# A two-layer transformer tower with routed experts: earlier row loads, a later clearing of scratch, reordered shared work, and wider narrow products

**Profile.** The page is one execution under the profiler, slowest core; times in us unless marked ns, Lnnn a source line. Parts: engine busy times, 40 slices in busy tenths (PEclk is TensorE's granted clock), DMA queues, the critical chain, the costliest instruction groups (busy, mean ns, idle before and its releaser), DMA issues. The chain is left out here.

```text
span 1046.2 us, 17391 instructions
## 1 busy us (share of the span) xinstructions
PE 855.8 (82%) x6398; PEld 613.2 (59%) x6398; DVE 553.1 (53%) x1626; ACT 363.0 (35%) x1000; POOL 194.1 (19%) x238
## 2 busy tenths in 40 slices
PE   5778988979889879888798898886756987878792
PEld 4546756747767667567476675652546744545481
DVE  1336576565676655766666766546332434333333
ACT  0324415415334244154153341431312334444440
POOL 2001212212213122222130131221310000000025
PEclk8669999998999989999999999897878899999997
DMA  9920000010000010000100000202710211111113
GB/s 372 379 75 16 2 1 11 1 40 1 2 11 1 2 40 2 7 5 1 40 1 2 10 1 1 71 1 77 294 63 1 75 31 41 31 40 31 41 41 104
DMA packets 24966, 51.32 MB, mean 49 GB/s; under 512 B 3936, under 2 KB 20896, under 8 KB 23344
## 3 DMA queue, kind: packets, MB, share of 16 engines
q1 hardware_dynamic: 20896, 44.10, 11.7%
q0 software_dynamic: 3840, 4.49, 1.6%
q10 hardware_dynamic: 144, 1.57, 0.4%
HBM read 34.20 MB, written 15.93 MB: 48 GB/s over the span
## 5 line engine op out<-in xcount | busy, mean ns | idle before, releaser
L473 PE MATMUL ps<-arena,xT 128*119 128x256 f32 (+4 forms) x360 | 89.9, 375 | 25.1 <-ACT xT L820 14.6
L1510 PE MATMUL ps<-arena,xsT 128*128 x192 | 91.4, 599 | 0.0
L473 PEld LDWEIGHTS ps<-arena,xT 128*119 128x119 f32 (+1 forms) x360 | 57.2, 196 | 47.5 <-ACT xT L820 15.5
L590 PE MATMUL ps<-arena,xT 128*119 128x512 f32 (+1 forms) x160 | 84.4, 655 | 0.2 <-DVE area L1234 0.2
L1017 POOL TENSOR_TENSOR rstd<-ve,roots 119x1 f32<-119x1 f32 (+1 forms) x60 | 35.1, 585 | 257.9 <-DVE ve L1102 257.6
L1636 POOL DMA_INDIRECT token_rows<-expert_out,posu x20 | 22.5, 1123 | 235.6 <-DMA expert_out<-y 229.8
L1181 DVE TENSOR_REDUCE mxh<-ps 119x4 f32<-119x476 f32 (+1 forms) x80 | 45.6, 604 | 38.7 <-PE ps L544 25.7
L820 ACT ACTIVATE xT<-ps 128x238 f32<-128x238 f32 x70 | 25.7, 368 | 114.5 <-PE ps L464 114.5
L857 ACT ACTIVATE area<-ps,mxh 119x119 f32<-119x119 f32 (+1 forms) x160 | 40.0, 355 | 51.7 <-DVE mxh L1181 51.7
L1694 DVE COPY xsT<-ps 128x256 f32<-128x256 f32 x24 | 10.2, 424 | 88.0 <-PE ps L1503 88.0
L857 ACT ACTIVATE arena<-ps,mxh 119x119 f32<-119x119 f32 x160 | 42.8, 388 | 38.2 <-DVE mxh L1181 38.2
(11 more groups left out here) (324 smaller groups left out, 1918.9 us busy)
## 6 DMA issues: line engine op xcount, KB each, us to landing
arena<-in_experts SPq DMA_DIRECT2D x8, 1536.0 KB, 9.9
expert_rows<-zeros SPq DMA_DIRECT2D x8, 1152.0 KB, 12.1
arena<-in_l SPq DMA_DIRECT2D x1, 3882.0 KB, 27.5
arena<-in_patches SPq DMA_DIRECT2D x10, 357.0 KB, 4.2
xs<-expert_rows SPq DMA_DIRECT2D x24, 128.0 KB, 2.0
expert_out<-y SPq DMA_DIRECT2D x24, 128.0 KB, 1.7
arena<-in_l SPq DMA_DIRECT2D x1, 2789.0 KB, 12.9
arena<-in_l0f SPq DMA_DIRECT2D x1, 2700.0 KB, 18.8
```

What stands on the lines that cost most here:

```text
L473: last = mm(PS[u][:tk, bank, 0:n], xT[u][:, (at + c) * TOK:(at + c) * TOK + tk], w[:, c * n:(c + 1) * n], start=(c == 0), stop=(c == KC - 1))
L590: last = mm(PS[u][:tk, 1 + j % 3, :], xT[u][:, c * TOK:c * TOK + tk], C["w_exp0"][:, c * NE0 * E + j * 512:c * NE0 * E + (j + 1) * 512], s ...
L1510: last = mm(PS[u][:, 1 + p, :], xsT[u][:, c * 128:(c + 1) * 128], view(arena[:], e_at + (p * KC + c) * FF, [1, FF]), start=(c == 0), stop= ...
```

**Timings so far.**

| what | value |
|---|---|
| profiled execution, its own time | 1048.07 us |
| span of its core | 1046.2 us |
| PE busy / DVE / ACT / POOL | 855.8 / 553.1 / 363.0 / 194.1 us |
| granted TensorE clock, mean | 0.919 of full |
| 705 to 725 us: PE busy, granted clock | 12.78 us, 0.84 |
| 725 to 745 us: PE busy, granted clock | 14.39 us, 0.61 |
| 765 to 785 us: PE busy, granted clock | 10.06 us, 0.66 |
| 785 to 805 us: PE busy, granted clock | 14.21 us, 0.84 |
| 110 to 700 us: PE busy, granted clock | 516.46 us, 0.95 |
| 850 to 1002 us: granted clock | 0.97 to 1.00 |
| 700 to 830 us: PE waits at L794 (shared down product) for VectorE | 6.7 + 5.8 us, 4 times |
| 0 to 110 us: PE waits at L464 for the transfer of layer 0's constants | 2.7 us, once |
| last output tile's store issued / last gather's landing ends | 1008.27 / 1041.66 us |
| gathers by GpSimd (L1636) | 20, some 1.41 us apart |

**Computes.**

```python
h = tok(x)                                  # 64 sequences: 16 patches x 768 -> 256, plus a class token: 17 x 256
h = h + attn0(ln(h))                        # 16 heads of 16, full softmax
h = h + ffn0(ln(h))                         # rope, causal attention, layer norm,
                                            # gate to top 2 of 8 linear experts 256 -> 256, layer norm
h = h + attn1(ln(h))                        # gated linear attention: 4 memories (top 2 routed, capacity 9)
                                            # and a shared one; 4 heads; rms norm, silu gate, w_o
def ffn1(x):                                # x: 1088 tokens x 256, all float32
    scores = softmax(x @ Wr)                # 8 experts
    w, idx = top_k(scores, 2); w = w / w.sum(-1)
    g = silu(x @ Wg[e]); u = x @ Wu[e]      # 256 -> 512
    out = sum over the two chosen e of w * ((g * u) @ Wd[e])   # 512 -> 256
    return out + (silu(x @ Sg) * (x @ Su)) @ Sd                # shared expert
h = h + ffn1(ln(h))
```

**Patch.** Six things are changed. (1) Row tiles have four buffers, and the load of tile j+4 is issued ahead of the store of j. (2) The clearing of the expert regions waits for the transfers of the late constants. (3) PLACES for the last group's back, route and the shared parts are new numbers, so that the parts of the shared tiles stand among those of the last group on each engine. (4) In the shared tiles TensorE computes the gate product of tile n before the down product of n-1. (5) Products with 4, 8 or 64 columns are computed 96 columns wide. The columns over are written beside the result, and norm_w and w_r trade places in their pack. (6) Gathers are counted by four groups and not by two, and VectorE weighs the first four groups one tile later.

```diff
+FILL_G = 96
+AHEAD = 4
...
-        "back_last": (-237.6, -130.5, -71.1, 124.3, 242.7, ..., 618.5, 629.4),
-        "route_last": (629.5, 629.5, 629.5),
-        "shared": (558.1, 600.5, 633.9, 672.9, 679.8, 679.8, 801.8, 826.4, 842.4, 847, 850.4, 880.6),
+        "back_last": (0.7, 1.8, 4.2, 6, 7.7, 9.5, ..., 37.4, 38.5),
+        "route_last": (43.5, 44.6, 47.8),
+        "shared": (-8, -4.6, -1.2, 8.2, 9.1, 15.9, 25.3, 26.2, 33, 42.4, 43.3, 53.2),
...                                            (PE's; those of ACT, POOL and DVE likewise)
             sp.wait_ge(pool_ready, 1)
+            sp.wait_ge(landed["late"], 32)
             for e in range(NE1):
                 sp.dma_start(xs_d[e * REGION:...], zeros...).then_inc(cleared, 16)
...
+            def gate_product(u, tk, w, n, at=0):
+                for c in range(KC):
+                    last = mm(PS[u][:tk, 0, 0:FILL_G], xT[u][:, (at + c) * TOK:(at + c) * TOK + tk],
+                              view(C[w], c * n, [1, FILL_G]), start=(c == 0), stop=(c == KC - 1))
+                return last
...
-                rows_product(u, tk, 0, C["w_gate0"], NE0).then_inc(gate["f"], 1)
+                gate_product(u, tk, "w_gate0", NE0).then_inc(gate["f"], 1)
...
-                rows_product(u, tk, 0, C["w_gate1"], MEM).then_inc(gate["b"], 1)
+                gate_product(u, tk, "w_gate1", MEM).then_inc(gate["b"], 1)
...
-                rows_product(u, tk, 0, C["w_r"], NE1, at=2).then_inc(gate["b"], 1)
+                gate_product(u, tk, "w_r", NE1, at=2).then_inc(gate["b"], 1)
...                                            (w_k's and o_mem's 64 columns: n = min(FILL_G, what is left of the row))
+                yield
+                gated(0)
+                yield
+                upped(0)
+                for n in range(1, TAIL_TILES):
+                    yield
+                    gated(n)
+                    yield
+                    downed(n - 1)
+                    yield
+                    upped(n)
+                yield
+                downed(TAIL_TILES - 1)
...
         def load(j):
-            if j >= 2:
-                sp.wait_ge(r_turned, j - 1)
+            if j >= AHEAD:
+                sp.wait_ge(r_turned, j - AHEAD + 1)
             at = sp.value_load(tru[0:1, j:j + 1], ...)
-            sp.dma_start(xs[j % 2][:], ...).then_inc(row_landed[j % 2], 16)
+            sp.dma_start(xs[j % AHEAD][:], ...).then_inc(row_landed[j % AHEAD], 16)
...
-        load(0)
-        load(1)
+        for j in range(AHEAD):
+            load(j)
         for j in range(TILES):
-            if j + 2 < TILES:
-                load(j + 2)
+            if j + AHEAD < TILES:
+                load(j + AHEAD)
             store(j)
...
-            while weighed < GROUPS and (t == ALL - 1 or weighed < 2 * (t - END)):
+            while weighed < GROUPS and (t == ALL - 1 or weighed < 4 * (t - END - 1)):
```

More of the change, by code:

```diff
@@ L91 @@
            ("iota64", SLOT), ("window_m", MCOLS), ("window_s", DALL - DM), ("hsel", H1),
-           ("bmask9", 3 * SEQS), ("bmask17", SEQS), ("w_o", KC * E), ("norm_w", E), ("w_r", KC * NE1)],
+           ("bmask9", 3 * SEQS), ("bmask17", SEQS), ("w_o", KC * E), ("w_r", KC * NE1), ("norm_w", E)],
 }
@@ L131 @@
         "route_mid": (288.9, 299.7, 404.5),
-        "back_last": (-237.6, -130.5, -71.1, 124.3, 242.7, 263.9, 271.3, 277.2, 277.3, 277.5, 277.5, 297.4, 297.4, 330.2,
-                      365.2, 395.3, 397.8, 416, 422.7, 431.5, 464.5, 518.6, 539.7, 545, 618.5, 629.4),
-        "route_last": (629.5, 629.5, 629.5),
-        "shared": (558.1, 600.5, 633.9, 672.9, 679.8, 679.8, 801.8, 826.4, 842.4, 847, 850.4, 880.6),
+        "back_last": (0.7, 1.8, 4.2, 6, 7.7, 9.5, 10.4, 11.8, 14.4, 17.2, 18.3, 20.6, 21.2, 21.9, 22.6, 23.2, 24, 25.7, 27,
+                      27.7, 28.4, 29.1, 29.9, 32.5, 37.4, 38.5),
+        "route_last": (43.5, 44.6, 47.8),
+        "shared": (-8, -4.6, -1.2, 8.2, 9.1, 15.9, 25.3, 26.2, 33, 42.4, 43.3, 53.2),
     },
@@ L151 @@
         "route_mid": (109.2, 123.7),
[L152 to L155, removed]
+        "back_last": (1.4, 3.3, 4.5, 6.2, 8, 8.4, 10.2, 10.7, 11.3, 17.4, 18.2, 19.8, 21.4, 22.4, 22.9, 23.4, 24.4, 31.8,
+                      38.1),
+        "route_last": (44.2, 46.2),
+        "shared": (-6.2, 1, 1.9, 18.1, 19, 35.2, 36.1, 51.4),
     },
@@ L166 @@
         "route_mid": (39.7,),
-        "back_last": (-402.1, -396.8, -383.2, -335.4, -309.3, -231.1, -204, -176.4, -142.8, 60.2),
-        "route_last": (60.3,),
+        "back_last": (9.4, 10.1, 18.2, 22.9, 23.8, 24.5, 25.4, 26.4, 35.5, 42.2),
+        "route_last": (49.9,),
         "shared": (),
@@ L185 @@
         "route_mid": (574.4, 579.6, 761.9),
[L186 to L189, removed]
+        "back_last": (0, 2.7, 3.6, 8.1, 9.7, 10.7, 14.6, 19.9, 22.4, 24.4, 27.2, 30.1, 34, 35.5, 40.5, 42.8),
+        "route_last": (45.5, 46.4, 48.5),
+        "shared": (-3.5, 2.8, 12.7, 13.6, 19.9, 29.8, 30.7, 37, 46.9, 47.8, 49.6, 56.8),
     },
@@ L657, in back @@
                     for c in range(KC):
-                        last = mm(PS[u][:, 1, 256 + m * SLOT:256 + (m + 1) * SLOT], C["wk"][:, (c * MEM + m) * 128:(c * MEM + m + 1) * 128],
-                                  xg[u][:, c * 256 + m * SLOT:c * 256 + (m + 1) * SLOT], start=(c == 0), stop=(c == KC - 1))
+                        n = min(FILL_G, (MEM - m) * SLOT)
+                        last = mm(PS[u][:, 1, 256 + m * SLOT:256 + m * SLOT + n], C["wk"][:, (c * MEM + m) * 128:(c * MEM + m + 1) * 128],
+                                  xg[u][:, c * 256 + m * SLOT:c * 256 + m * SLOT + n], start=(c == 0), stop=(c == KC - 1))
                 last.then_inc(qm_prod, 1)
@@ L730, in back @@
                     for hd in range(H1):
-                        last = mm(PS[u][:, 1, mp * E + hd * DV:mp * E + (hd + 1) * DV], AbM[u][:, (mp * H1 + hd) * 128:(mp * H1 + hd + 1) * 128],
-                                  vM[u][:, mp * E + hd * DV:mp * E + (hd + 1) * DV], start=True, stop=True)
+                        n = min(FILL_G, E - hd * DV)
+                        last = mm(PS[u][:, 1, mp * E + hd * DV:mp * E + hd * DV + n], AbM[u][:, (mp * H1 + hd) * 128:(mp * H1 + hd + 1) * 128],
+                                  vM[u][:, mp * E + hd * DV:mp * E + hd * DV + n], start=True, stop=True)
                 last.then_inc(om_prod, 1)
@@ L766, in shared, with gated @@
                 w_up = lambda p, c, f: arena[:, (p * KC + c) * FF + f * 128:(p * KC + c) * FF + (f + 1) * 128]
-                for n in range(TAIL_TILES):
-                    g_bank = 3 * (n % 2)
-                    yield
+                def gated(n):
                     if n == 0:
@@ L777, in shared, with upped @@
                         for c in range(KC):
-                            last = mm(PS[0][:, g_bank, f * TOK:(f + 1) * TOK], w_up(0, c, f),
+                            last = mm(PS[0][:, 3 * (n % 2), f * TOK:(f + 1) * TOK], w_up(0, c, f),
                                       xT_all[:, (c * GROUPS + n) * TOK:(c * GROUPS + n + 1) * TOK], start=(c == 0), stop=(c == KC - 1))
                     last.then_inc(sh_gated, 1)
-                    yield
+                def upped(n):
                     if n >= 1:
@@ L788, in shared, with downed @@
                     last.then_inc(sh_upped, 1)
-                    yield
+                def downed(n):
                     pe.wait_ge(sh_inner, n + 1)
@@ L1429, in expert_phase @@
     steps_, trf, tru = sb("row_steps", [128, TILES * NE1]), sb("tile_row_f", [128, TILES]), sb("tile_row_u", [128, TILES], mybir.dt.int32)
-    xs, xsT, eg, hm, hmT, y = ([sb(f"{n}{u}", [128, w]) for u in (0, 1)]
-                               for n, w in (("xs", E), ("xsT", E), ("ex", FF), ("hm2", FF), ("hmT2", FF), ("y", E)))
+    xs = [sb(f"xs{n}", [128, E]) for n in range(AHEAD)]
+    xsT, eg, hm, hmT, y = ([sb(f"{n}{u}", [128, w]) for u in (0, 1)]
+                               for n, w in (("xsT", E), ("ex", FF), ("hm2", FF), ("hmT2", FF), ("y", E)))
     tables = sem("tables")
-    row_landed, y_stored = [sem(f"row_landed{u}") for u in (0, 1)], [sem(f"y_stored{u}") for u in (0, 1)]
+    row_landed, y_stored = [sem(f"row_landed{n}") for n in range(AHEAD)], [sem(f"y_stored{u}") for u in (0, 1)]
     (r_turned, r_copied, gated, upped, logged, lowered, sigmoided, multiplied, inner, i_turned, i_copied, downed, y_copied, y_added,
@@ L1437, in expert_phase @@
         "i_copied", "downed", "y_copied", "y_added", "dve_link", "act_link"))
-    fetched = [sem(f"fetched{p}") for p in range(PAIRS)]
+    fetched = [sem(f"fetched{p}") for p in range(-(-GROUPS // 4))]
     summed = sem("summed")
@@ L1471, in load @@
         def load(j):
-            if j >= 2:
-                sp.wait_ge(r_turned, j - 1)
+            if j >= AHEAD:
+                sp.wait_ge(r_turned, j - AHEAD + 1)
             at = sp.value_load(tru[0:1, j:j + 1], min_val=0, max_val=NE1 * REGION - 128)
```

(12 more changed lines are left out.)

**Estimate beforehand.** The prediction saw two stretches where TensorE stands idle: routed tiles waiting for row loads, and the last group with the shared tiles behind it. It summed 1046 - 34 - 27 - 1 = 984 us, range 972 to 999 us.

**After the run.** The kernel now needs 6.0% less time.

The changed kernel takes 983.06 us (median of 4 runs, 980.97 to 986.95); the kernel before, timed with it, takes 1046.01 us (median of 3 runs, 1045.28 to 1047.39). The ratio is 0.9401, with a 95% interval of 0.9362 to 0.9439, so the change makes the kernel 6% faster. A fourth run of the kernel before took 2076.37 us and is left out here; with it the median would be 1046.7 us.

The account below looks back on a forecast made before the run.

Parts of the forecast that it names:

- The routed tiles: Second phase's routed tiles: loads four ahead take store and transfer off the chain; a tile every 5.85 us, about -34 us.
- The last group and the shared tiles: Last group's norm to second phase: shared tiles fill the last group's gaps; 88 us becomes about 61 us, -27 us.
- The clock in the last group: Last group: with shared tiles among its steps, products run at a higher clock; no size of its own given.
- The wide products: Products in the groups: widening costs under 0.1 us each and may hold the clock there, 0 to -3 us.
- The later clearing: Start of the kernel: clearing later may save 1 or 2 us.
- The end: After the last output tile's store: 20 gathers, 1.41 us apart, still begin there, so the end is not moved.
- The sum: Whole kernel: the terms taken from the time before, 1046 - 34 - 27 - 1 = 984 us.

**Why the prediction was right.**

The measured 983.06 us lies 1 us from the predicted 984. The main cause is the row loads: in the routed tiles of the second phase the load of a row tile no longer stands on SyncE's queue behind a store that waits for the tile just computed. The loads alone, four ahead, took the kernel from 1045.8 to 1012.61 us. The second cause is that the shared tiles no longer run one after the other behind the last group, each with a wait. With only the new places (the shared tiles' parts among the last group's) and the new order (the gate product of a shared tile ahead of the down product of the one before) the kernel took 1021.05 us, and with the wide products added 1015.71 us.

**The routed tiles.** It was predicted that TensorE's 21 waits (30.6 us) go away, tiles come 5.85 us apart in place of 7.49, and 34 us are gained. Measured are 5.81 us and 35.4 us from the second phase's first product to the last store (34.9 us with the loads alone). A tile gains more than its wait of some 1.46 us because the first transpose behind the wait also takes 0.33 us on the chain and 0.11 without it. That ScalarE and VectorE can follow this pace had only the last tiles behind it, which needed no load and came 5.60 us apart; it held, and TensorE waits for VectorE there once, 1.6 us. What the prediction did not say is which half of "four ahead" does it. With the two buffers of before, and only the store moved behind one more load, the kernel took 1008.14 us, and the phase 158.4 us against 158.6 us with four buffers. So it is the order on the queue, and the buffers added are not needed. The Trainium skill (Trainium Kernel Development and Optimization, Best Practices) advises double-buffering to overlap transfers with computing. The trace of the kernel before qualifies it: it had two buffers, and TensorE still waited 30.6 us.

**The last group and the shared tiles.** From the turn of the last group's rows to the second phase, 88 us before, 61 us were predicted and 59.9 us came. The size was right and the reason only in part. The prediction put all of it to the shared tiles filling the last group's gaps, and charged nothing to the new order of the shared products. That order alone, with the tiles still behind the last group, gave 15.3 us here, since a wait of 2.89 us also lowers the clock of the products behind it: a shared tile took 10.10 us with it and 5.30 us without. The places alone, with the old order, gave 20.3 us, and both 25.7 us. They overlap, so their shares can't be added, and in the total time the order added nothing once the places were new: 1020.7 us without it and 1021.05 us with it.

**The clock in the last group.** It was predicted that its products run at a higher clock once the shared tiles are among them. The profiles agree, one of each kernel: from 718 to 745 us the granted clock was 0.68 before and 0.94 in the changed kernel, and with new places and order alone, products as narrow as before, it was 0.81. Sixteen products with the gate weights took 1.97 us before and 1.09 us in both others. The first products behind the waits of 1.7 and 0.55 us still ran at the lower clock: in the changed kernel four products of 256 columns took 1.91 us there (near 1.2 GHz), and 3 us later four of the same size took 1.03 us (2.4 GHz).

**The wide products.** They were given 0 to -3 us, by the clock in the groups. They gave 5.3 us by the medians (1021.05 to 1015.71 us, taken on two chips, with ratios whose intervals overlap), and by the profiles 3.1 us from group 8's last routing product to the second phase and 1.9 us in the phase. Whether these 5 us are the width's is open. In the profile with new places, new order and wide products the last group ran at a granted clock of 1.00, but in the changed kernel, as wide, at 0.94, and with narrow products the new places and the old order had 0.87. The phase's first 48 products, 8.58 us with the narrow products and 5.59 us with the wide ones, also took 5.59 us with the new order alone and narrow products. In the full groups, from group 1's last routing product to group 7's (218.00 to 647.47 us before, 211.60 to 641.57 us after), it is 429.5 us in the kernel before and 430.0 us in the changed one, so nothing is gained there.

**The later clearing.** 1 to 2 us were predicted from it. It was not run alone, and that stays open. The profile shows 3.7 us gained up to group 8's last routing product, but kernels that keep the old clearing reach the same product anywhere from 711.49 to 717.00 us, and the changed one at 713.33 us is inside that spread.

**The end.** It was predicted not to move. From the last output tile's store to the end it is 37.93 us before and 37.94 us after.

**The sum.** The terms were 34, 27 and 1 us. The profiles show 35.4, 28.1 and 3.7 us, which is 67.1; the medians show 63.0. The 3.7 us lie within what profiles of the same work differ by, and the rest is 63.4. That the forecast came within 1 us is luck in part: the executions of the kernel before range from 1041.36 to 1050.05 us over all comparisons, the one of 2076.37 us left aside.

**What to carry to other kernels.**

When a transfer is on the critical chain although it has two buffers, look at what stands ahead of its issue on the queue: a load behind a store that waits for the newest result is not a load ahead, and one step's shift of the store may do what more buffers would. A wait of TensorE is priced with the slower products behind it, not by its own length; put an independent product that is already due ahead of the one that waits. Two repairs of the same idle time overlap, so run each alone before crediting either. One profile of each kernel does not show what sets the clock in a stretch: look at every kernel that shares the stretch.

**What the runs showed that I had not expected.**

Behind the same waits of 1.7 and 0.55 us, the same products of the last group ran at either clock. In the changed kernel four products of 96 columns took 0.80 us and the next four, of 256 columns, 1.91 us; with its new places, new order and wide products but the old loads and the old clearing they took 0.49 and 1.03 us. So more than 1 us between two profiles of these eight products may be the clock's alone. The Trainium skill (TensorE: Matmul & The Clock Gate, HAM oscillation — how this bites in real kernels) tells of a kernel whose products start at the lower clock after each of its waits for data. The shared tiles of the kernel before agree: eight down products took 2.94 us behind a wait of 2.89 us and 1.89 us without one.

The first 80 us differ between profiles of kernels whose work there is the same. In the six kernels with the old clearing and the narrow products, the kernel before among them, the turn of group 0's rows at the head of its back part began between 87.15 and 92.58 us, and the granted clock from 20 to 80 us went from 0.76 down to 0.65. In the changed kernel it began at 85.95 us, with a clock of 0.82. So of the 6.6 us between the two kernels' single profiles there, up to 5.4 us need no change at all, and only the last 1.2 us could be the later clearing's. Of these 6.6 us, 5.9 are left at group 7's last routing product and 3.7 at group 8's. In between some of the changed kernel's products ran at the lower clock: sixteen products with the gate weights took 1.98 us there, and 1.09 us in the kernel that lacks only its loads and its clearing.

The same spread shows in the times. The executions of the kernel with four row buffers and of the one with two and the store moved all fall near 1008 or near 1012.5 us. The two that were profiled, 1007.59 and 1012.40 us, differ by 4.9 us at group 8's last routing product (711.66 and 716.58 us) and by under 0.2 us in the last group's stretch and in the second phase. So 4.5 us between two such medians is no gain of either kernel.
